# Two LSTM layers with routed networks: the first network in 15 and 7 vector operations, its work re-placed over the half steps

## The chip, the cores and the metric

One Trainium2 chip, one of its cores. The metric is device time in microseconds (us) for one execution of the kernel. The engines work side by side and each takes its instructions in program order: PE (TensorE, matmuls; its weight loads are listed as PEld), DVE (VectorE), ACT (ScalarE), POOL (GpSimd) and SP (SyncE, which issues DMAs). They wait for each other by semaphores. The granted TensorE clock is 1.00 in every row shown, that is 2.4 GHz.

## What is computed

x is 16 sequences x 128 steps x 128 features. Two blocks are added to it, one after the other. Each is an LSTM with 128 hidden units and a network applied to every step's output:

```python
def step(carry, xw_t):                       # both LSTMs, 128 steps one after the other
    preact = xw_t + prev_h @ Wh              # [16, 512]
    i, f, o, g = split(preact, 4)
    next_c = sigmoid(f) * prev_c + sigmoid(i) * tanh(g)
    next_h = sigmoid(o) * tanh(next_c)

# first network (routed)
normalized = sigmoid(scores / temperature)   # 8 cluster scores, 64 tile scores a token
gate = piecewise linear function of normalized through 8 knots
cluster = argmax(gate of the 8 clusters); tile = argmax(gate of the 8 tiles of that cluster)
comp = tanh(gelu(xf @ compress_w1 + b1) @ compress_w2 + b2)            # 2 numbers a token
hh   = relu(comp @ spline_w1[tile] + spline_b1[tile])                  # 16 numbers
mag  = hh @ spline_w2[tile] + spline_b2[tile]
y    = layernorm(xf + mag * directions[tile] * output_scale) * gamma + beta
x    = x + y
# second network
s = xf @ Win + bin;  h = relu(s[..., None] * W1 + b1);  g = sum(h * W2) + b2
x = x + g @ Wout + bout
```

## The kernel before, in words

The 128 steps are cut into 16 chunks of 8 steps; a chunk is 8 steps x 16 sequences = 128 tokens, so everything that is not recurrent works on 128x128 tiles. The program is unrolled into 20 rounds (`ROUNDS`). In a round r, layer 0 runs the 8 steps of chunk r, and layer 1 runs 18 steps behind (`lstm1_step`: its first two steps in a round belong to chunk r-3, the others to r-2). A round has 16 half steps, called halves here: the even ones are layer 0's steps, the odd ones layer 1's. Layer 0 runs in rounds 0 to 15, layer 1 from half 5 of round 2 to half 3 of round 18, so rounds 0, 1 and 16 to 18 have only one layer.

One half, with the names of the trace: PE adds h @ Wh to the preactivations in PSUM (L500, 12 matmuls with `h_high`, then 8 with `h_low`; the state is split into two 16-bit parts). ACT takes tanh of the four gates (L704). DVE multiplies (`mixed`, L940) and adds up the cell (`gates`, L947). ACT takes tanh of the cell (L708). DVE writes `h_high` (L953) and `h_now` (L958), and POOL subtracts them to `h_low` (L394). The next step of the same layer, two halves later, starts from these.

The rest is put in between by hand. Every engine's program calls `fill` at fixed places of each half, and the lists at the top (L43 to L70) say what goes where. On DVE the places of half k are (k, 0) between `mixed` and the cell, (k, 1) between the cell and `h_high`, (k, 2) and (k, 3) behind `h_now`. On ACT (k, 0) is between the gates' and the cell's tanh, and (k, 1) behind the latter. On POOL (k, 0) is ahead of `h_low` and (k, 1) behind it. On PE `fill(k)` comes behind the 20 recurrent matmuls of half k, `between` inside them. Since each engine works in order, an operation that waits holds up all that is behind it.

What the lists place, for the chunk c0 = r-1 whose layer 0 ended in the round before:
- scores on PE in half 0, tanh and gelu on ACT in half 1, then `route_step` on DVE: 23 steps (`ROUTE_AT`) that build a sigmoid, the piecewise linear gate by six operations a time (`calibrate`), the first largest by four (`first_of_largest`), once for clusters and once for tiles. POOL multiplies the two selections to `one_hot` (L413, `TILE_AT`), PE turns it (L621, `TURN_TILE_AT`), and PE gathers the tile's row with it (L533, `GATHER_AT`).
- `spline_step`: 9 steps on DVE (`SPLINE_AT`) and `bn_aggr` (`AGGREGATE_AT`), with POOL's power of -1/2 (L421, `RSTD_AT`), end in `x1_tok` (L1086), which PE turns (L640, `TURN_X1_AT`) for the input part of layer 1.
- the input parts x @ Wx of the coming chunk (L476): four pairs of fp32 matmuls for each layer (`L0_X_AT`, `L1_X_AT`; numbers from 16 on are halves of the next round).

And for the second network of the chunks r-3 and r-4: `ffn1_in` on PE, eight `relu` on ACT (L716, `RELU_AT`), eight `inner_sum` on DVE (L1043, L1046, `INNER_AT`), the last matmul `ps_d<-wout,inner` on PE (L590, `FFN1_END_AT`), and `o_tok` on DVE (L1103, `OUT_AT`), which adds what POOL kept in `x1_keep` (L429, `KEEP_AT`). The output is then stored by SP.

Of the kernel before, what the change touches and what calls it, by code (L numbers as in the profile page):

```python
# [123 lines left out]
def build(nc, io, out):  # L124
    with ExitStack() as ctx:
# [248 lines left out]
        def _(pool):  # L374
# [22 lines left out]
            def fill(r, half, after):  # L397
                p = r.parity
                c, cx = r - 1, r - 2
# [7 lines left out]
                if (half, after) == TILE_AT and c.real:  # L407

                    pool.wait_ge(route, c.count(ROUTE, ROUTE))
                    if not c.first:  # L410
                        pool.wait_ge(one_hot_ps_ready, c.count(1))
                    for copy in range(2):
                        hot = nc.gpsimd.tensor_tensor(  # L413
                            one_hot[:, NT * copy:NT * copy + NT].rearrange("p (c j) -> p c j", c=NC),
                            in_cluster[:, :].unsqueeze(2).to_broadcast([TOK, NC, TPC]),
                            in_local[:, :].unsqueeze(1).to_broadcast([TOK, NC, TPC]), ALU.mult)
                    hot.then_inc(one_hot_ready, 1)
# [4 lines left out]
                if (half, after) == KEEP_AT and cx.real:  # L422

                    if (r - 4).real:
                        pool.wait_ge(o_ready, (r - 4).count(1, 1))
                    if cx.first:
                        pool.wait_ge(ffn1_const_ready, 1)
# [734 lines left out]
```

## Time and profile before

| what | value |
|---|---|
| time of three runs | 355.35, 355.48 (median), 355.50 us |
| the profiled execution | 355.54 us, its span 353.7 us |
| PE busy | 294.2 us, 83% of the span |
| DVE busy | 284.6 us, 80% |
| ACT busy | 197.6 us, 56% |
| POOL busy | 92.5 us, 26% |
| DMA | 4.58 MB in all, 13 GB/s on the mean |

A row of a timeline or of a chain gives the start in us, the duration in us, the engine, the line, and what was written from what; "[0.60 <-X]" is the time the engine sat idle before it and what ended that. Times of a matmul's end are modelled, so starts are the surer numbers. A busy share near 80% on two engines does not say which of them sets the pace; that is read from what waits last in a stretch.

### The profile page before, as it was taken

How to read it: one execution, taken by the hardware profiler on the slowest of the kernel's cores; microseconds unless marked ns; L12 is line 12 of the kernel's file. 1: busy time of each engine (PE TensorE's matmuls, PEld its weight loads, DVE VectorE, ACT ScalarE, POOL GpSimd, SP SyncE). 2: the span in 40 equal slices, each digit the busy share in tenths (PEclk: the TensorE clock that was granted, in tenths of full speed). 3: DMA queues.
4: the chain of work that ended last, by engine and by line, in shares of the span. 5: the costliest groups of instructions: out<-in, count | busy, mean ns of one | idle time of the engine just before them, and what ended most of it. 6: DMA issues, size and time to landing. Idle time of an engine off the chain costs nothing.

```text
span 353.7 us, 14939 instructions
## 1 busy us (share of the span) xinstructions
PE 294.2 (83%) x5727; PEld 253.7 (72%) x5727; DVE 284.6 (80%) x1834; ACT 197.6 (56%) x859; POOL 92.5 (26%) x369
## 2 busy tenths in 40 slices
PE   5356789999999999999999999999999998766541
PEld 4344577879797878787878878797979786644430
DVE  3478677789888988898898989898988898876353
ACT  3423344566666666565656565666666665644444
POOL 2040214142323223322323231324132323221110
DMA  3310000000000000000000000000000000000000
GB/s 88 88 21 3 9 3 10 2 12 2 4 19 3 17 6 17 2 20 2 19 4 18 2 19 2 18 5 8 12 4 19 9 5 9 2 10 1 9 3 15
DMA packets 8256, 4.58 MB, mean 13 GB/s; under 512 B 2975, under 2 KB 7672, under 8 KB 8184
## 3 DMA queue, kind: packets, MB, share of 16 engines
q1 hardware_dynamic: 8024, 3.36, 3.7%
q8 instruction: 45, 0.74, 0.9%
q10 hardware_dynamic: 160, 0.27, 0.2%
q14 instruction: 27, 0.22, 0.2%
HBM read 2.57 MB, written 1.05 MB: 10 GB/s over the span
## 4 chain that ended last, share of the span: by engine, by line
DVE 44%; PE 26%; ACT 14%; POOL 6%; issue 6%; SPq 2%; DMA 1%; ACTq 0%; DVEq 0%
PE pre L500 17%; DVE mixed L940 8%; DVE gates L947 7%; PE pre L476 5%; ACT cell_tanh L708 5%; DVE h_high L953 5%; ACT gates L704 4%; DVE inner L1046 3%; ACT relus L716 3%; POOL rstd L421 3%; POOL one_hot L413 3%; DVE h_now L958 2%; DVE seg L984 2%; DVE gate_v L992 2%; DVE seg L988 2%
## 5 line engine op out<-in xcount | busy, mean ns | idle before, releaser
L500 PEld LDWEIGHTS pre<-h_high,whb 128*128 128x128 bf16 x3048 | 113.6, 107 | 66.8 <-DVE h_high L953 60.6
L500 PE MATMUL pre<-h_high,whb 128*128 128x16 f16 x3048 | 126.8, 177 | 31.6 <-DVE h_high L953 29.3
L394 POOL TENSOR_TENSOR h_low<-h_now,h_high 128x16 f16<-128x16 f32 x256 | 56.7, 221 | 238.7 <-DVE h_now L958 238.7
L708 ACT ACTIVATE cell_tanh<-gates 128x16 f32<-128x16 f32 x256 | 55.0, 215 | 91.7 <-DVE gates L947 87.8
L500 PE MATMUL pre<-h_low,whb 128*128 128x16 f16 x2032 | 95.6, 176 | 2.9 <-POOL h_low L394 2.9
L476 PE MATMUL pre<-x_t,wx 128*128 128x128 f32 x256 | 95.6, 485 | 1.0 <-ACT wx L674 0.6
L704 ACT ACTIVATE gates<-pre 128x64 f32<-128x64 f32 x256 | 55.1, 215 | 45.5 <-PE pre L500 38.5
L500 PEld LDWEIGHTS pre<-h_low,whb 128*128 128x128 bf16 x2032 | 74.9, 105 | 4.6 <-POOL h_low L394 4.3
L940 DVE SCALAR_TENSOR_TENSOR mixed<-gates 128x48 f32<-128x48 f32 x256 | 53.4, 209 | 26.3 <-ACT gates L704 20.3
L476 PEld LDWEIGHTS pre<-x_t,wx 128*128 128x128 f32 x256 | 63.7, 313 | 1.4 <-issue 0.7
L953 DVE TENSOR_TENSOR h_high<-mixed,cell_tanh 128x16 f16<-128x16 f32 x256 | 46.3, 181 | 19.4 <-ACT cell_tanh L708 14.0
L716 ACT ACTIVATE relus<-s,kb,kw 128x128 f32<-128x128 f32 x128 | 60.8, 482 | 0.0
L947 DVE SCALAR_TENSOR_TENSOR gates<-mixed 128x16 f32<-128x16 f32 x256 | 47.6, 186 | 5.8
L958 DVE TENSOR_TENSOR h_now<-mixed,cell_tanh 128x16 f32<-128x16 f32 x256 | 43.1, 168 | 0.0
L1046 DVE SCALAR_TENSOR_TENSOR inner<-relus,kw,inner 128x128 f32<-128x128 f32 x112 | 39.0, 348 | 1.0
L699 ACT ACTIVATE pre<-bias_q 128x256 f32<-128x256 f32 x62 | 22.7, 368 | 0.0
L590 PE MATMUL ps_d<-wout,inner 128*128 128x128 f32 x32 | 12.1, 483 | 4.5 <-DVE inner L1046 4.5
L621 PE MATMUL ps_b<-identb,one_hot 128*128 128x128 bf16 x16 | 4.2, 265 | 9.1 <-POOL one_hot L413 9.1
L590 PEld LDWEIGHTS ps_d<-wout,inner 128*128 128x128 f32 x32 | 8.1, 313 | 4.8 <-DVE inner L1046 4.8
L421 POOL TENSOR_TENSOR rstd<-var_eps,minus_half 128x1 f32<-128x1 f32 x16 | 9.5, 595 | 7.3 <-DVE var_eps L1078 7.3
L413 POOL TENSOR_TENSOR one_hot<-in_cluster,in_local 128x64 bf16<-128x64 f32 x32 | 8.7, 293 | 5.4 <-DVE in_local L1007 5.2
L621 PEld LDWEIGHTS ps_b<-identb,one_hot 128*128 128x128 bf16 x16 | 1.7, 104 | 10.3 <-issue 10.3
(165 smaller groups left out, 315.1 us busy)
## 6 DMA issues: line engine op xcount, KB each, us to landing
x_tok<-in_x SPq DMA_DIRECT2D x16, 64.0 KB
out_x<-o_tok SPq DMA_DIRECT2D x16, 64.0 KB
wh<-in_L_cond_Wh SPq DMA_DIRECT2D x2, 256.0 KB, 3.2
wx<-in_L_cond_Wx ACTq DMA_DIRECT2D x1, 256.0 KB, 3.9
wx<-in_L_cond_Wx SPq DMA_DIRECT2D x1, 256.0 KB, 4.1
beta<-in_L_ffn_norm_beta SPq DMA_DIRECT2D x1, 64.0 KB, 3.0
gamma<-in_L_ffn_norm_gamma SPq DMA_DIRECT2D x1, 64.0 KB, 3.7
table<-in_L_ffn_directions SPq DMA_DIRECT2D x2, 32.0 KB, 2.3
```

What stands on the lines that cost most here:

```text
L394: nc.gpsimd.tensor_tensor(h_low[l][p][:, now], h_now[l][:, :], h_high[l][p][:, now], ALU.subtract).then_inc(part_ready[l][1], 1)
L476: pe.matmul(bank, wx[l][:, g * D:(g + 1) * D], src[:, :], start=False, stop=False, skip_group_check=True)
L500: mm = pe.matmul(pre[l][p][:, q, s], whb[l][:, wp, g * D:(g + 1) * D], h_part_of(l, was, part, before), start=False, stop=True, skip_group ...
L699: nc.scalar.activation(pre[l][p][:, at].rearrange("d q s b -> d q (s b)"), bias_q[:, l, at].unsqueeze(2).to_broadcast([D, 2, TOK]), ACT.Id ...
L704: nc.scalar.activation(gates[l][:, IFO:IFO + 4], pre[l][c.parity][:, :, s], ACT.Tanh).then_inc(gates_ready[l], 1)
L708: nc.scalar.activation(cell_tanh[l][:, :], gates[l][:, CELL], ACT.Tanh, scale=0.5).then_inc(tanh_ready[l], 1)
L716: nc.scalar.activation(relus[:, j, :], s1[:, :], ACT.Relu, bias=kb1[:, j:j + 1], scale=kw1[:, j:j + 1]).then_inc(relus_ready, 1)
L940: nc.vector.scalar_tensor_tensor(out=mixed[l][:, :], in0=gates[l][:, IFO:IFO + 3], scalar=1.0, in1=gates[l][:, OPEN:CELL + 1:4], op0=ALU.a ...
L947: nc.vector.scalar_tensor_tensor(out=gates[l][:, CELL], in0=mixed[l][:, 2], scalar=0.5, in1=mixed[l][:, 1], op0=ALU.mult, op1=ALU.add).the ...
L953: nc.vector.tensor_tensor(h_high[l][c.parity][:, s * B:(s + 1) * B], mixed[l][:, 0], cell_tanh[l][:, :], ALU.mult).then_inc(part_ready[l][ ...
L958: nc.vector.tensor_tensor(h_now[l][:, :], mixed[l][:, 0], cell_tanh[l][:, :], ALU.mult).then_inc(h_ready[l], 1)
L1046: nc.vector.scalar_tensor_tensor(out=inner[:, :], in0=relus[:, j, :], scalar=kw2[:, j:j + 1], in1=inner[:, :], op0=ALU.mult, op1=ALU.add). ...
```

## The change

It does the following.
- The gate as a sum of clipped ramps (`bends`) on the tanh itself: 3 operations in place of 6, of 56 columns in place of 64, and no sigmoid. The selection of the cluster is folded into its use. `one_hot` is written by DVE in one operation of 128 columns; POOL only writes `in_cluster`. 15 operations in place of 23, and two of POOL's.
- The spline's constant goes into the sum's last column and the output scale into the table: 7 operations in place of 9. `var_eps` moves from DVE to POOL, ahead of the power, and both stand behind `h_low` of half 13.
- `x1_tok` has four buffers in place of a copy: POOL's `x1_keep` and `ffn1_const` go. `b2` is added in `inner_sum` 0, and `bout` by one more bf16 matmul behind L590; its row is loaded by one more DMA early in SP's queue.
- Nearly all places move, as in the diff. The second layer stays 18 steps behind.

```diff
-ROUTE = 23
-ROUTE_AT = [(1, 1), (1, 2), (1, 3), (2, 0), (2, 1), (2, 2), (2, 3), (3, 0), (3, 1), (3, 2), (3, 3), (4, 0), (4, 1),
-            (4, 2), (5, 0), (5, 1), (5, 1), (5, 2), (6, 0), (6, 1), (6, 1), (6, 2), (7, 0), (7, 1), (7, 1)]
-SPLINE_AT = [(9, 1), (9, 2), (9, 3), (10, 0), (10, 1), (10, 2), (11, 1), (12, 0), (12, 1)]
-AGGREGATE_AT = 11
-INNER_AT = [(12, 2), (13, 1), (13, 3), (14, 1), (15, 1), (16, 1), (17, 1), (18, 1)]
-OUT_AT = (4, 1)
-L0_X_AT = [10, 11, 12, 13]
-L1_X_AT = [15, 17, 18, 19]
+ROUTE = 14
+ONE_HOT = ROUTE
+ROUTE_AT = [(1, 1), (1, 2), (2, 1), (2, 1), (3, 1), (3, 1), (4, 1), (4, 1), (5, 1), (5, 1), (6, 1), (6, 1), (7, 1), (7, 1),
+            (8, 1), (8, 2), (9, 1)]
+SPLINE_AT = [(10, 1), (10, 1), (11, 1), (11, 2), (12, 1), (13, 1), (14, 1)]
+AGGREGATE_AT = 13
+INNER_AT = [(12, 2), (13, 2), (14, 2), (15, 1), (15, 2), (16, 1), (16, 2), (20, 2)]
+OUT_AT = (5, 2)
+L0_X_AT = [11, 12, 13, 14]
+L1_X_AT = [17, 18, 19, 20]
-FFN1_END_AT, TURN_X_AT, FFN1_IN_AT = 4, 5, [6, 7]
-TURN_TILE_AT, GATHER_AT, TURN_X1_AT = 8, 9, 14
-TANHS_AT, GELU_AT, X_T_AT, S1_AT = (1, 0), (1, 1), (5, 0), (7, 0)
-H_TOK_AT, TILE_T_AT, SPLINE_ROW_AT, X1_T_AT = (8, 0), (8, 0), (9, 0), (14, 0)
-RELU_AT = [(10, 0), (10, 1), (11, 0), (12, 0), (13, 0), (14, 0), (15, 0), (16, 0)]
-BIAS0_AT, BIAS1_AT = [(2, 1), (3, 1)], [(4, 1), (6, 1)]
+FFN1_END_AT, TURN_X_AT, FFN1_IN_AT = 5, 8, [6, 7]
+TURN_TILE_AT, GATHER_AT, TURN_X1_AT = 9, 10, 15
+TANHS_AT, GELU_AT, X_T_AT, S1_AT = (1, 0), (1, 1), (8, 0), (7, 0)
+H_TOK_AT, TILE_T_AT, SPLINE_ROW_AT, X1_T_AT = (8, 1), (9, 0), (10, 0), (15, 0)
+RELU_AT = [(11, 0), (12, 0), (12, 1), (13, 0), (14, 0), (14, 1), (16, 0), (20, 0)]
+BIAS0_AT, BIAS1_AT = [(2, 0), (3, 0)], [(5, 0), (6, 0)]
-TILE_AT, RSTD_AT, KEEP_AT, X_BETA_AT = (7, 0), (11, 0), (8, 1), (10, 1)
+CLUSTER_AT, RSTD_AT, X_BETA_AT = (5, 0), (13, 1), (15, 1)
...
-            sp.dma_start(bias3[:, :], row("L0_ffn_compress_b1").to_broadcast([3, CH])).then_inc(w_bias, 16)
+            sp.dma_start(bias3[:, 0:CH], row("L0_ffn_compress_b1").to_broadcast([3, CH])).then_inc(w_bias, 16)
+            sp.dma_start(bias3[:, CH:], row("L1_ffn_bout").to_broadcast([3, D])).then_inc(w_bias, 16)
...
+                if (half, after) == CLUSTER_AT and c.real:
+                    pool.wait_ge(route, c.count(ROUTE, 6))
+                    nc.gpsimd.tensor_scalar(in_cluster[:, :].rearrange("p (a c) -> p a c", a=2),
+                                            rank[:, :].unsqueeze(1).to_broadcast([TOK, 2, NC]), rank_m[:, 0:1], None,
+                                            ALU.is_equal).then_inc(cluster_ready, 1)
                 if (half, after) == RSTD_AT and c.real:
-                    pool.wait_ge(norm_step, c.count(4, 3))
+                    pool.wait_ge(norm_step, c.count(3, 2))
+                    nc.gpsimd.tensor_scalar(var_eps[:, :], mean_var[:, 1:2], 4.0 * EPS_LN, None, ALU.add).then_inc(var_ready, 1)
+                    pool.wait_ge(var_ready, c.count(1, 1))
                     nc.gpsimd.tensor_tensor(rstd[:, :], var_eps[:, :], minus_half[:, :], ALU.pow).then_inc(rstd_ready, 1)
...
                 if half == FFN1_END_AT and c2.real:
                     pe.wait_ge(inner_step, c2.count(HALF, HALF))
-                    pe.matmul(ps_d[:, 0:D], inner[:, :], wout2[:, :], start=True, stop=True).then_inc(ffn1_ps_ready, 1)
+                    pe.matmul(ps_d[:, 0:D], inner[:, :], wout2[:, :], start=True, stop=False, skip_group_check=True)
+                    pe.matmul(ps_d[:, 0:D], ones3[:, :], biasb[:, CH:], start=False, stop=True,
+                              skip_group_check=True).then_inc(ffn1_ps_ready, 1)
...
+                    done(nc.vector.tensor_scalar(table[:, C_DIR:], table[:, C_DIR:], scale2[:, :], None, ALU.mult))
...
                 if i == 0:
-                    ins = nc.vector.scalar_tensor_tensor(out=away3, in0=wide(src), scalar=float(KNOTS - 1), in1=knotwise(kpos),
+                    ins = nc.vector.scalar_tensor_tensor(out=away3, in0=wide(src), scalar=0.5 * (KNOTS - 1), in1=knotwise(kpos),
                                                          op0=ALU.mult, op1=ALU.subtract)
                 if i == 1:
-                    ins = nc.vector.tensor_tensor(seg3, away3, knotwise(slopes), ALU.mult)
+                    ins = nc.vector.scalar_tensor_tensor(out=seg3, in0=away3, scalar=0.0, in1=knotwise(bends),
+                                                         op0=ALU.max, op1=ALU.mult)
                 if i == 2:
-                    ins = nc.vector.tensor_tensor(seg3, seg3, knotwise(knots), ALU.add)
...
+                    dve.wait_ge(cluster_ready, c.count(1, 1))
+                    if not c.first:
+                        dve.wait_ge(one_hot_ps_ready, c.count(1))
+                    nc.vector.scalar_tensor_tensor(out=one_hot[:, :].rearrange("p (c j) -> p c j", c=2 * NC),
+                                                   in0=rank[:, :].unsqueeze(1).to_broadcast([TOK, 2 * NC, TPC]),
+                                                   scalar=rank_m[:, 1:2],
+                                                   in1=in_cluster[:, :].unsqueeze(2).to_broadcast([TOK, 2 * NC, TPC]),
+                                                   op0=ALU.is_equal, op1=ALU.mult).then_inc(one_hot_ready, 1)
...
-                    nc.vector.tensor_scalar(inner[:, :], relus[:, 0, :], kw2[:, 0:1], None, ALU.mult).then_inc(inner_step, 1)
+                    nc.vector.tensor_scalar(inner[:, :], relus[:, 0, :], kw2[:, 0:1], kb2[:, :], ALU.mult, ALU.add).then_inc(inner_step, 1)
...
                     dve.wait_ge(rstd_ready, c.count(1, 1))
-                    nc.vector.scalar_tensor_tensor(out=x1_tok[:, :], in0=centred[:, :], scalar=rstd[:, :],
+                    nc.vector.scalar_tensor_tensor(out=x1_tok[c.quarter][:, :], in0=centred[:, :], scalar=rstd[:, :],
                                                    in1=x_beta[c.parity][:, :], op0=ALU.mult, op1=ALU.add).then_inc(x1_ready, 1)
```

## Rows read from the trace of the kernel before

**Rows 1.** Windows by stretch: busy time and instruction count of each engine, clock, DMA.
```profile
28.68:46.25 17.57, 12.44 (x189) 9.98 (x189) 13.23 (x82) 6.37 (x30) 3.22 (x12) 1.00 0.02 5
176.77:195.48 18.71, 17.80 (x357) 15.59 (x357) 16.68 (x111) 11.87 (x53) 5.51 (x21) 1.00 0.04 11
```

**Rows 2.** Chain of waits, round 17, layer 1 alone: start, duration, engine, tile, line.
```profile
330.41 0.78 PE pre L500 x20
...
331.21 0.23 ACT gates L704
...
331.47 0.22 DVE mixed L940
...
331.71 0.18 DVE gates L947
...
332.17 0.19 DVE h_high L953
...
332.40 0.60 PE pre L500 x14
```

**Rows 3.** Timeline of PE's matmuls, round 9 and the start of round 10.
```profile
176.04 0.51 PE L500 MATMUL pre<-h_high,whb 128*128 128x16 f16 x12
...
178.34 0.51 PE L500 MATMUL pre<-h_high,whb 128*128 128x16 f16 x12
...
179.48 0.51 PE L500 MATMUL pre<-h_high,whb 128*128 128x16 f16 x12
...
180.06 0.78 PE L590 MATMUL ps_d<-wout,inner 128*128 128x128 f32 x2
...
181.79 0.49 PE L500 MATMUL pre<-h_high,whb 128*128 128x16 f16 x12
...
190.15 0.49 PE L500 MATMUL pre<-h_high,whb 128*128 128x16 f16 x12
...
193.73 0.49 PE L500 MATMUL pre<-h_high,whb 128*128 128x16 f16 x12
...
194.76 0.51 PE L500 MATMUL pre<-h_high,whb 128*128 128x16 f16 x12
```

**Rows 4.** Timeline of all engines, round 9, halves 8 and 9.
```profile
185.30 0.26 PE L621 MATMUL ps_b<-identb,one_hot 128*128 128x128 bf16 x1 [0.54 <-POOL one_hot L413]
...
186.53 0.45 POOL L429 TENSOR_TENSOR x_keep<-x_tok,ffn_const 128x128 f32<-128x128 f32 x1
...
186.66 0.35 DVE L947 SCALAR_TENSOR_TENSOR gates<-mixed 128x16 f32<-128x16 f32 x1
```

**Rows 5.** Timeline of all engines, round 9, halves 11 and 12.
```profile
189.56 0.17 DVE L1128 BATCH_NORM_AGGREGATE mean_var<-stats 128x2 f32<-128x6 f32 x1
...
190.00 0.59 POOL L421 TENSOR_TENSOR rstd<-var_eps,minus_half 128x1 f32<-128x1 f32 x1 [0.39 <-DVE var_eps L1078]
...
190.48 0.17 DVE L947 SCALAR_TENSOR_TENSOR gates<-mixed 128x16 f32<-128x16 f32 x1
...
190.71 0.35 DVE L1086 SCALAR_TENSOR_TENSOR x_tok<-centred,rstd,x_beta 128x128 f32<-128x128 f32 x1
...
190.98 0.17 DVE L953 TENSOR_TENSOR h_high<-mixed,cell_tanh 128x16 f16<-128x16 f32 x1
```

**Rows 6.** Groups of instructions by line: count, busy us, mean ns, idle before.
```profile
L1046 DVE SCALAR_TENSOR_TENSOR inner<-relus,kw,inner 128x128 f32<-128x128 f32 x112 | 39.0, 348 | 1.0
```

**Rows 7.** Chain of waits, the start.
```profile
3.17 0.46 SPq L323
...
7.74 3.73 DMA gamma<-in_L_ffn_norm_gamma
```

**Rows 8.** Timeline of all engines, round 18, after layer 1's last step.
```profile
344.31 0.17 DVE L958 TENSOR_TENSOR h_now<-mixed,cell_tanh 128x16 f32<-128x16 f32 x1
344.40 0.28 DVE L1103 TENSOR_TENSOR o_tok<-ps_d,x_keep 128x128 f32<-128x128 f32 x1
...
344.56 0.21 POOL L394 TENSOR_TENSOR h_low<-h_now,h_high 128x16 f16<-128x16 f32 x1 [1.76 <-DVE h_now L958]
```

More of the change, by code:

```diff
@@ L234, in build @@
         centred = sb("centred", [TOK, D])
-        x1_tok = sb("x1_tok", [TOK, D])
-        x1_keep = [sb(f"x1_keep{p}", [TOK, D]) for p in range(2)]
+        x1_tok = [sb(f"x1_tok{p}", [TOK, D]) for p in range(4)]
         x1_t = sb("x1_t", [D, TOK])
@@ L258, in build @@
         const_ready = sem("const_ready")
+        kb2_clear = sem("kb2_clear")
         pool_step = sem("pool_step")
@@ L406, in fill @@
                         nc.gpsimd.tensor_tensor(whb[1][:, 2], wh[1][:, :], whb[1][:, 1], ALU.subtract).then_inc(l1_w_ready, 1)
[L407 to L417, printed above, removed]
+                if (half, after) == CLUSTER_AT and c.real:
[3 more added lines that the diff above has]
+                                            ALU.is_equal).then_inc(cluster_ready, 1)
                 if (half, after) == RSTD_AT and c.real:
-                    pool.wait_ge(norm_step, c.count(4, 3))
+                    pool.wait_ge(norm_step, c.count(3, 2))
+                    nc.gpsimd.tensor_scalar(var_eps[:, :], mean_var[:, 1:2], 4.0 * EPS_LN, None, ALU.add).then_inc(var_ready, 1)
+                    pool.wait_ge(var_ready, c.count(1, 1))
                     nc.gpsimd.tensor_tensor(rstd[:, :], var_eps[:, :], minus_half[:, :], ALU.pow).then_inc(rstd_ready, 1)
[L422 to L427, printed above, removed]
-                    pool.wait_ge(x1_ready, cx.count(1, 1))
-                    nc.gpsimd.tensor_tensor(x1_keep[p][:, :], x1_tok[:, :], ffn1_const[:, :], ALU.add).then_inc(x1_kept, 1)
                 if (half, after) == X_BETA_AT and r.real:
@@ L565, in fill @@
                         if part == 0:
-                            pe.matmul(ps_a[:, SCORES:SCORES + CH], ones3[:, :], biasb[:, :], start=False,
+                            pe.matmul(ps_a[:, SCORES:SCORES + CH], ones3[:, :], biasb[:, 0:CH], start=False,
                                       stop=False, skip_group_check=True)
                     scored.then_inc(scores_ready, 1)
-                if half == 3 and r.k is None and r.n == 1:
-                    pe.wait_ge(w_ffn1, 224)
-                    pe.matmul(ps_d[:, 0:D], kb2[:, :].to_broadcast([M, TOK]), wout2[0:M, :], start=True, stop=False)
-                    pe.matmul(ps_d[:, 0:D], ones1[:, :], bout[:, :], start=False, stop=True).then_inc(const_ps_ready, 1)
                 if half == 1 and r.first:
@@ L724, in fill @@
                     prepare_lstm1(half)
-                if here == (4, 0) and r.k is None and r.n == 1:
-                    act.wait_ge(const_ps_ready, 1)
-                    nc.scalar.activation(ffn1_const[:, :], ps_d[:, 0:D], ACT.Identity).then_inc(ffn1_const_ready, 1)
                 if here in BIAS0_AT and (r.k is not None or r.n < CHUNKS - 1):
@@ new lines, in route_step @@
+                if n < 3:
+                    calibrate(tanhs[:, 0:NC], c, n)
+                elif n < 6:
+                    first_of_largest(0, n - 3)
+                elif n == 6:
+                    nc.vector.scalar_tensor_tensor(out=sel[:, :].rearrange("p (j c) -> p c j", j=TPC),
+                                                   in0=rank[:, :].unsqueeze(2).to_broadcast([TOK, NC, TPC]),
+                                                   scalar=rank_m[:, 0:1],
+                                                   in1=tanhs[:, NC:].rearrange("p (c j) -> p c j", c=NC),
+                                                   op0=ALU.is_equal, op1=ALU.mult).then_inc(route, 1)
+                elif n == 7:
```

157 lines of the change are left out of this document (65 added, 92 removed).

## The prediction, made before the changed kernel had run

> **What bounds the kernel now.** I read the windows first, then the chain of waits in a stretch with one layer, then PE's timeline. A round with both layers takes 18.71 us, PE busy 17.80 and DVE 16.68 of it [rows 1]: neither is far from full, and the share does not say which one paces. The single layer shows the bare loop [rows 2]. From the start S of a half's recurrent matmuls the gates' tanh begins 0.80 later, `mixed` 1.06, the cell 1.30, `h_high` 1.76, and the same layer's next S at 1.99. Two layers interleaved could so do a pair of halves in 1.99, a round in 15.9.
>
> Call S(k) the start of half k. In PE's rows [rows 3] a half that also holds a pair of fp32 matmuls takes 1.14 (S(3) 178.34 to S(4) 179.48) without a wait: 0.58 for the 20 recurrent ones, 0.57 for the pair. The half with the scores takes 1.03 (193.73 to 194.76). So eight halves with input parts, and the one of L590, are PE's. From these rows the round splits: S(1) to S(6) 5.75, S(6) to S(13) 8.36, S(13) to S(0) 3.58, S(0) to S(1) 1.03; sum 18.72. The middle part is the slow one: seven halves at 1.19, of which three hold an input part. What ends its waits: PE idle 0.54 for POOL's `one_hot`, the cell stretched to 0.35 beside `x_keep` (0.17 otherwise) [rows 4, 5], spline steps ahead of `mixed`, and the power on POOL ahead of `h_low`.
>
> **The change part by part, in a steady round.** I lay the new round out from the same durations. Operations at (k, 1) on DVE stand in the 0.46 between the cell and `h_high`, which is ACT's time; two small ones of 0.2 to 0.25, the second waiting for the first, just fill it. That holds for all pairs of route steps: 15 + 7 operations in place of 23 + 9 cost nothing there, and the old ones ahead of `mixed` go.
>
> *S(0) to S(6).* 1.03, then 1.14 in halves 1 to 4, 5.59 in all; `x_beta` (POOL, 0.5) now falls on the cell of half 0. Its price lies between nothing and the 0.18 that `x_keep` cost [rows 4]; I take 0.15, of which about 0.07 passes to PE. S(5) = 5.67, S(4) = 4.53. Now the last `inner_sum` stands at (4, 2), behind `h_now` of half 4, and L590 in half 5 waits for it. `h_high`(4) starts at S(4) + 1.78, the sum 0.17 later (0.09 for each of the two writes, as `h_now` to `o_tok` in [rows 8]), and it takes 0.35 [rows 6]: done at 6.82, PE at 6.88. PE wanted it at S(5) + 0.58 = 6.25 [rows 3]: a **new wait of 0.63**, with all recurrent matmuls of half 6 behind it on PE. It needn't wait before: the sum stood at (2, 1). Then 0.57, and the bf16 matmul of `bout` between nothing and 0.08 (the scores' half: 0.45 over six matmuls): I take 0.08. S(6) = 7.53, against 6.78 before: **+0.75**.
>
> *S(6) to S(13).* No wait for POOL's `one_hot`: DVE writes it by cell(8) + 0.09 + 0.35 = S(8) + 1.74. For 128 columns the bounds are 0.28 and 0.35, the two 128-wide forms in [rows 5, 8]; PE gets there at S(9) + 0.58, waits some 0.2, and S(10) is bound by the loop anyway. The odd layer's loop decides: S(7) = S(6) + 0.88 (0.58 and four small matmuls at 0.075), S(9) = S(7) + 2.02 (a turn matmul inside), S(11) = S(9) + 2.13, because `h_tok` at (8, 1) now delays the next gates' tanh on ACT by 0.12; then two PE halves of 1.14. Sum 7.31 against 8.36: **-1.05**.
>
> *S(13) to S(0).* The second new wait. cell(13) = S(13) + 1.37 (a `relu` of 0.39 at (12, 1) holds ACT 0.07 too long). From it: aggregate at 0.09, `centred` at 0.28 (it waits for the 0.17 of the aggregate [rows 5]), `h_high` 0.26 later at 0.54, `h_now` 0.63, `h_low` on POOL 0.25 later [rows 8] at 0.88, the next POOL instruction at 1.05. `var_eps` on POOL has no row: between nothing (it hides in the pipeline) and 0.21, the 128x16 form [rows 8]; I take 0.20. POOL's wait for its own result has none either: between nothing and 0.25, I take 0.15. The power starts at 1.40, lasts 0.59 [rows 5], DVE starts `x1_tok` 0.12 after its end (190.59 to 190.71), at 2.11. But DVE reached that place at cell(14) + 0.09, about 1.30: **DVE stands 0.8 us** in front of `h_high`(14), which starts at 2.38 instead of 1.66. Before, the power ran from before `h_low`, and `x1_tok` came 0.23 behind the cell [rows 5], about 0.14 late. Also PE now turns `x1_tok` in half 15, directly: its end 2.46, PE 0.06 later, 0.24 to 0.28 for half of an fp32 pair, so S(0) = cell(13) + 2.78. From S(13): 4.15 against 3.58: **+0.57**.
>
> Round: 7.53 + 7.31 + 4.15 = 18.99, against 18.72: +0.27, in the 12 rounds 4 to 15: **+3.2**.
>
> *The other rounds.* Start: one more DMA ahead of gamma in SP's queue, 0.46 + 0.05 [rows 7], and the first half with a turn of `raw` waits for gamma on PE: +0.5. Round 0: two more small operations where DVE is as late as PE, +0.25. Round 1, layer 0 alone, took 17.57 [rows 1] against 8 x 1.99 = 15.9; DVE's long route chain goes, the scaled table (0.25) comes: 16.4, -1.15. Rounds 2 and 3 have no L590 yet, so its wait is missing: by the same working about -0.9 together. Round 16, layer 1 alone: the route chain goes, but there the power costs 0.9 (DVE's wait, then ACT's copy of the turned tile ahead of the cell's tanh) and `o_tok` at (5, 2) makes PE wait 0.45 in half 6; net -0.15. Round 17: the latter, +0.35. End: in round 18 the last `relu` and `inner_sum` of chunk 14 come behind layer 1's last step. `o_tok` started at 344.40 [rows 8]; now: the relu ends near 344.6, 0.35 for the sum, 0.06, 0.78 for L590 [rows 3], 0.12: 345.9; +1.5, and one `bout` matmul more: +1.6. Outside steady rounds: +0.65.
>
> Sum: 355.54 (profiled execution, 0.06 above the median of the three runs) + 3.2 + 0.65 = **359.4**; less the 0.06, 359.3 on the median.
>
> The Trainium skill, SBUF — State Buffer, on the engine side of the ports, says that a VectorE instruction with two SBUF inputs contends with a GpSimd instruction that reads SBUF, and that the one that starts second blocks for the whole instruction. The trace agrees here [rows 4]: the cell, second to start, took 0.35 instead of 0.17 and ended just behind the POOL operation's end (187.01 against 186.98), as the rule has it. Were it to hold for every operation beside it, `x_beta` over half 0 would cost up to 0.5 in place of my 0.15; PE's slack takes 0.1 of it, and the round would be some 0.3 longer, the total near 363.
>
> **The rivals.**
> 1. *The two POOL costs without a row are nothing.* `var_eps` and POOL's wait for itself hide. This is the other side: `x1_tok` comes 0.35 earlier, in 15 rounds, -5.2: **354.2**, faster. It decides the sign where the two together cost less than about 0.1 us (3.9 / 15 = 0.26 below my 0.35). For it: POOL instructions follow each other at less than their length (`h_low` to the next at 0.17 for 0.21). Against: a wait stands between them here.
> 2. *One of the two waits is covered*, say PE finds the last `inner_sum` done because DVE runs ahead: 359.3 - 12 x 0.63 = **351.7**; with the power covered too (0.8 in 15 rounds), 339.7. Against it: PE's way to L590 in half 5 doesn't depend on half 4's `h_high`, DVE's way to the sum does.
> 3. *The waits cancel with other costs*: the same time within 0.2%, 354.8 to 356.2, between 1 and the forecast.
> 4. *Thinning doesn't do what it says*: DVE still delays the loops in the middle part, because pairs of waiting operations at (k, 1) overrun the 0.46. At 0.1 in each of 7 halves, 13 rounds: +9, **368**; `x_beta` blocking whole, 363, is the milder form.
>
> **How the numbers follow.** Forecast and its surroundings (356.3 to 362.5) 0.58; rival 1 0.15; rival 2 0.09; rival 3 0.08; rival 4 0.10. Faster by over 0.2%: 0.24; within 0.2% (0.7 us, what a measurement of this kernel can tell from no change): 0.08; slower: 0.68. The unknown POOL costs move the time by -5.2 and +1.7, each tenth of a microsecond in a round's length by 1.2 to 1.5. The range goes from 353.8, which takes in rival 1, to 364.0: it leaves out rival 2 and the worse half of 4. The likeliest case alone has 356.3 to 362.5.
>
> **What would show it.** Right: PE idle before L590 near 0.6 in every round from 4 on, released by DVE L1046's line; DVE idle 0.8 before `x1_tok`, released by the power; PE idle before the turn of `x1_tok`; no `one_hot` wait on the loop; S(6) to S(13) near 7.3; the middle halves near 1.0. Wrong: the power starting within 0.2 of the end of half 13's `h_low`, or rounds under 18.7. What would make it wrong is above all an error of 0.2 us in one of the three parts, times 12.

## The result, and the profile after

The changed kernel takes **365.94 us** (median of 4 runs, 365.75 to 366.20), the kernel before 355.42 on the same chip: ratio 1.0296, interval 1.0279 to 1.0314. It is slower, as forecast, but by 10.5 us instead of 3.8, and outside the range, whose upper end was 364.0. The profiled execution has a span of 364.2 us (before 353.7); the granted clock is 1.00 in both.

The page of the changed kernel: span, busy times, the engines' shares of the chain that ended last, and three groups (line, engine, operation, tiles, count | busy us, mean ns of one | idle before it, what ended it):

```profile
span 364.2 us, 14773 instructions
...
PE 293.8 (81%) x5739; PEld 259.7 (71%) x5739; DVE 274.5 (75%) x1677; ACT 207.7 (57%) x858; POOL 90.5 (25%) x352
...
PE 44%; DVE 33%; ACT 8%; issue 7%; POOL 5%; SPq 2%; DMA 1%; DVEq 0%; ACTq 0%
...
L572 PE MATMUL ps_d<-wout,inner 128*128 128x128 f32 x32 | 12.7, 501 | 13.3 <-DVE inner L1030 13.3
L624 PE MATMUL ps_b<-ident,x_tok 128*128 128x128 f32 x16 | 7.6, 475 | 14.5 <-DVE x_tok L1064 14.5
...
L1064 DVE SCALAR_TENSOR_TENSOR x_tok<-centred,rstd,x_beta 128x128 f32<-128x128 f32 x16 | 5.6, 351 | 11.4 <-POOL rstd L416 11.4
```

DVE does 157 instructions and 10.1 us less (before 284.6 us), and the kernel is slower. The lower groups say where to look. L572 is the last matmul of the second network (L590 before), L624 the turn of `x1_tok`, L1064 the write of `x1_tok`. In the kernel before the first and the last of these stood 4.5 and 1.1 us in all:

```profile
L590 PE MATMUL ps_d<-wout,inner 128*128 128x128 f32 x32 | 12.1, 483 | 4.5 <-DVE inner L1046 4.5
...
L1086 DVE SCALAR_TENSOR_TENSOR x_tok<-centred,rstd,x_beta 128x128 f32<-128x128 f32 x16 | 5.6, 352 | 1.1 <-POOL rstd L421 0.3
```

They are the two waits that the prediction called new. The wait that was to go [rows 4] is all but gone. PE's turn of `one_hot`, the group in the kernel before:

```profile
L621 PE MATMUL ps_b<-identb,one_hot 128*128 128x128 bf16 x16 | 4.2, 265 | 9.1 <-POOL one_hot L413 9.1
```
and in the changed one:

```profile
L605 PE MATMUL ps_b<-identb,one_hot 128*128 128x128 bf16 x16 | 4.2, 266 | 2.7 <-DVE one_hot L1015 0.8
```

Windows of the changed kernel, with the columns of [rows 1]: round 1 with one layer, and a steady round.

```profile
29.04:46.23 17.19, 10.49 (x184) 8.54 (x183) 11.94 (x73) 6.37 (x29) 3.51 (x12) 1.00 0.02 6
199.23:218.61 19.38, 17.77 (x359) 16.09 (x357) 16.12 (x103) 12.61 (x54) 5.40 (x20) 1.00 0.03 10
```

The steady round is 19.38 us (before 18.71 in [rows 1]), PE is busy for as long as before, DVE 0.56 less. What was added on these two is idle time. By stretches, between the same `h_high` in both traces:

| stretch | forecast | measured |
|---|---|---|
| start and round 0 | +0.75 | +0.36 |
| round 1 (layer 0 alone) | -1.15 | -0.38 |
| rounds 2 and 3 | -0.9 | -0.6 |
| rounds 4 to 15 | +3.2 | +8.5 |
| round 16 | -0.15 | +0.4 |
| round 17 | +0.35 | +0.5 |
| end | +1.6 | +1.7 |

The forecast column adds up to 3.7; its text had 0.65 for the parts outside the steady rounds where its own terms make 0.50. Measured: 10.5. Rounds 4 to 15 hold 5.3 of the 6.8 between them: 12 x 0.66 = 7.9, and 0.6 more in a few longer rounds and the change to round 16.

Timeline of the changed kernel, halves 4 to 6 of round 10 (start, duration, engine, line, operation, tiles, in brackets the idle time before and what ended it):

```profile
203.74 0.35 DVE L1030 SCALAR_TENSOR_TENSOR inner<-relus,kw,inner 128x128 f32<-128x128 f32 x1
...
204.14 0.80 PE L572 MATMUL ps_d<-wout,inner 128*128 128x128 f32 x2 [0.55 <-DVE inner L1030]
...
204.73 0.31 PE L573 MATMUL ps_d<-biasb,ones 128*128 128x128 bf16 x1
204.83 0.51 PE L487 MATMUL pre<-h_high,whb 128*128 128x16 f16 x12
```

PE stands 0.55 in front of L572, then L572 and L573 have to pass, and half 6's recurrent matmuls start at 204.83. The same view, halves 13 to 15:

```profile
213.64 0.18 DVE L933 SCALAR_TENSOR_TENSOR gates<-mixed 128x16 f32<-128x16 f32 x1
213.73 0.17 DVE L1104 BATCH_NORM_AGGREGATE mean_var<-stats 128x2 f32<-128x6 f32 x1
...
214.54 0.26 POOL L392 TENSOR_TENSOR h_low<-h_now,h_high 128x16 f16<-128x16 f32 x1 [1.12 <-DVE h_now L944]
...
214.78 0.22 POOL L414 TENSOR_SCALAR var_eps<-mean_var 128x1 f32<-128x1 f32 x1
...
215.08 0.57 POOL L416 TENSOR_TENSOR rstd<-var_eps,minus_half 128x1 f32<-128x1 f32 x1
...
215.76 0.35 DVE L1064 SCALAR_TENSOR_TENSOR x_tok<-centred,rstd,x_beta 128x128 f32<-128x128 f32 x1 [0.68 <-POOL rstd L416]
216.03 0.17 DVE L939 TENSOR_TENSOR h_high<-mixed,cell_tanh 128x16 f16<-128x16 f32 x1
...
216.16 0.48 PE L624 MATMUL ps_b<-ident,x_tok 128*128 128x128 f32 x1 [0.88 <-DVE x_tok L1064]
...
216.43 0.51 PE L487 MATMUL pre<-h_high,whb 128*128 128x16 f16 x12
```

`mean_var` is there at 213.90, but POOL takes it up only behind half 13's `h_low`, at 214.78. The power ends at 215.65, and both DVE (`x1_tok`, with half 14's `h_high` behind it) and PE (its turn, with half 0's matmuls behind it) have waited.

### The profile page after: what moved, and what is told of

Its sections match the earlier page's. It is cut to its first block, busy times and chain, and to the rows that moved or that the text cites. A ratio compares the mean times of both kernels' runs of the same rounds, so it can differ in the third digit from the quotient of the medians.

```text
span 364.2 us, 14773 instructions
## 1 busy us (share of the span) xinstructions
PE 293.8 (81%) x5739; PEld 259.7 (71%) x5739; DVE 274.5 (75%) x1677; ACT 207.7 (57%) x858; POOL 90.5 (25%) x352
## 3 DMA queue, kind: packets, MB, share of 16 engines
HBM read 2.57 MB, written 1.05 MB: 10 GB/s over the span
## 4 chain that ended last, share of the span: by engine, by line
PE 44%; DVE 33%; ACT 8%; issue 7%; POOL 5%; SPq 2%; DMA 1%; DVEq 0%; ACTq 0%
PE pre L487 24%; PE pre L463 7%; DVE mixed L926 6%; DVE gates L933 5%; ACT gates L688 4%; DVE h_high L939 4%; PE ps_d L572 3%; ACT cell_tanh L692 3%; DVE inner L1030 3%; POOL rstd L416 3%; PE ps_d L514 2%; DVE h_now L944 2%; PE ps_b L624 2%; PE ps_a L502 1%; DVE x_tok L1064 1%
## 5 line engine op out<-in xcount | busy, mean ns | idle before, releaser
L487 PEld LDWEIGHTS pre<-h_high,whb 128*128 128x128 bf16 x3048 | 120.6, 108 | 53.8 <-DVE h_high L939 47.3
L392 POOL TENSOR_TENSOR h_low<-h_now,h_high 128x16 f16<-128x16 f32 x256 | 61.7, 241 | 260.3 <-DVE h_now L944 260.3
L688 ACT ACTIVATE gates<-pre 128x64 f32<-128x64 f32 x256 | 56.2, 219 | 63.1 <-PE pre L487 52.4
L487 PEld LDWEIGHTS pre<-h_low,whb 128*128 128x128 bf16 x2032 | 76.0, 105 | 1.6
L939 DVE TENSOR_TENSOR h_high<-mixed,cell_tanh 128x16 f16<-128x16 f32 x256 | 44.3, 173 | 15.4 <-ACT cell_tanh L692 13.6
L572 PE MATMUL ps_d<-wout,inner 128*128 128x128 f32 x32 | 12.7, 501 | 13.3 <-DVE inner L1030 13.3
L624 PE MATMUL ps_b<-ident,x_tok 128*128 128x128 f32 x16 | 7.6, 475 | 14.5 <-DVE x_tok L1064 14.5
L572 PEld LDWEIGHTS ps_d<-wout,inner 128*128 128x128 f32 x32 | 8.0, 311 | 14.9 <-DVE inner L1030 14.9
L624 PEld LDWEIGHTS ps_b<-ident,x_tok 128*128 128x128 f32 x16 | 2.9, 182 | 16.2 <-DVE x_tok L1064 16.2
L1064 DVE SCALAR_TENSOR_TENSOR x_tok<-centred,rstd,x_beta 128x128 f32<-128x128 f32 x16 | 5.6, 351 | 11.4 <-POOL rstd L416 11.4
L738 ACT ACTIVATE x_t<-ps_b 128x128 f32<-128x128 f32 x16 | 4.4, 277 | 14.7 <-PE ps_b L624 14.7
```

The costliest lines, as they stand in the source:

```text
L392: nc.gpsimd.tensor_tensor(h_low[l][p][:, now], h_now[l][:, :], h_high[l][p][:, now], ALU.subtract).then_inc(part_ready[l][1], 1)
L487: mm = pe.matmul(pre[l][p][:, q, s], whb[l][:, wp, g * D:(g + 1) * D], h_part_of(l, was, part, before), start=False, stop=True, skip_group ...
L572: pe.matmul(ps_d[:, 0:D], inner[:, :], wout2[:, :], start=True, stop=False, skip_group_check=True)
L688: nc.scalar.activation(gates[l][:, IFO:IFO + 4], pre[l][c.parity][:, :, s], ACT.Tanh).then_inc(gates_ready[l], 1)
L939: nc.vector.tensor_tensor(h_high[l][c.parity][:, s * B:(s + 1) * B], mixed[l][:, 0], cell_tanh[l][:, :], ALU.mult).then_inc(part_ready[l][ ...
```

## The experiments

All are places in the lists at the top of the kernel, unless the diff shows otherwise. "The round" is the distance of `h_high` in half 0 of rounds 10 and 11, 18.72 before and 19.38 after; "the step into a half" is the distance of its `h_high` from that of the half before. Each ratio is against the kernel before on the same chip, which took 355.35 to 355.55. Differences in us are between medians, partly of different chips, so that 0.3 us is not to be told from none.

**1. The last sum early.**
```diff
-INNER_AT = [... (16, 2), (20, 2)]
+INNER_AT = [... (16, 2), (18, 2)]
-RELU_AT = [... (16, 0), (20, 0)]
+RELU_AT = [... (16, 0), (17, 1)]
```


> Changed kernel with the last relu at (17, 1) and the last inner_sum at (18, 2), that is half 2 in place of half 4. Theory (the sum behind half 4's h_now makes PE wait before L572): the idle of 0.64 before L572 goes from rounds 4 to 15, -7.7; in the tail the sum no longer comes behind the last step, -1.4; 365.9 - 9.1 = 356.8. Rival (PE's wait stands beside waits of the loops, which then end half 6): at most 0.2 a round, -2.4, and the tail: 362.1.

Measured: 360.35, ratio 1.0137 (1.0120 to 1.0154): -5.6 against the changed kernel, the round 19.07. That lies between the two expectations. Rounds 4 to 15 give 4.0 of it, and 1.6 comes from the end, behind layer 1's last step, where the sum no longer stands. The wait is real and costs, but its removal gives 0.31 a round where the idle row showed 0.55: S(0) to S(6) shrinks from 7.78 to 7.19, and S(6) to S(13) grows from 7.43 to 7.66. What PE meets next in half 6 is `ps_d`, still being read by `o_tok`: the group of PE's L514 in this kernel, with 4.2 us of new waits in 16 rounds (1.4 in the changed kernel).
```profile
L514 PE MATMUL ps_d<-h_high,win2b 128*128 128x128 f16 x48 | 8.0, 304 | 4.2 <-DVE o_tok L1079 4.2
```

**2. The power early.** POOL's `var_eps` and power go ahead of half 13's `h_low`.
```diff
-CLUSTER_AT, RSTD_AT, X_BETA_AT = (5, 0), (13, 1), (15, 1)
+CLUSTER_AT, RSTD_AT, X_BETA_AT = (5, 0), (13, 0), (15, 1)
```


> Changed kernel with var_eps and the power at (13, 0) on POOL, ahead of half 13's h_low. Theory (DVE and PE wait for the power): the power starts about 0.5 earlier and h_low of half 13 about 0.5 later, of which PE has slack; the idle before x_tok falls from 0.68 to 0.1 to 0.2, half 0's matmuls start 0.58 earlier. 14 rounds -8.1, round 1 and 16 -1.0 together: 356.8. Rival (h_low of half 13, now late, takes its place): gates of half 15 come 0.4 later and the gain is under 0.2 a round: 363.

Measured: 359.58, ratio 1.0115 (1.0100 to 1.0130): -6.4, the round 18.98. This too lies between theory and rival. Again the wait is real, and again only part of it (0.40 of 0.68) comes back: PE now stands 0.32 for `h_low`, as shown under 6. Round 1 stays at 17.18: there POOL was free before, and took `mean_var` up at once.

**3. x_beta in half 10.**
```diff
-CLUSTER_AT, RSTD_AT, X_BETA_AT = (5, 0), (13, 1), (15, 1)
+CLUSTER_AT, RSTD_AT, X_BETA_AT = (5, 0), (13, 1), (10, 1)
```


> Changed kernel with x_beta at (10, 1) as before, in place of (15, 1). Theory (x_beta stretches the cell of half 0 to 0.35, and half 1 to 2 takes 1.30 for 1.15): -0.15 in 14 rounds, given back in part where it stands beside half 11's cell, which has slack of an input part: -1.0 to -2.0, 364.4. Rival (the collision costs nothing, PE is the bound there anyway): 365.9.

Measured: 363.63, ratio 1.0230 (1.0215 to 1.0245): -2.3, the round 19.21. In the changed kernel's timeline the cell of half 0 ran beside `x_beta`:
```profile
217.73 0.45 POOL L424 TENSOR_TENSOR x_beta<-x_tok,beta 128x128 f32<-128x128 f32 x1
217.87 0.35 DVE L933 SCALAR_TENSOR_TENSOR gates<-mixed 128x16 f32<-128x16 f32 x1
```
The cell takes 0.35 for its usual 0.18, and the round gets back all of the 0.17: nothing of it was hidden in PE's slack. S(1) to S(2) falls from 1.30 to 1.20 and S(2) to S(3) from 1.22 to 1.14. Round 0, on the other hand, ends later than before the move (29.18 for 29.04).

**4. The sum and the power early together.** Edits 1 and 2.

> Changed kernel with both: the last inner_sum in half 2 and the power at (13, 0). Theory: the two waits lie in different parts of the round and add up, 365.9 - 9.1 - 9.1 = 347.7. Rival (one hides behind the other): no more than the better of the two alone, 356.

Measured: 354.06, ratio 0.9959 (0.9944 to 0.9974): -11.9, within 0.1 of 5.6 + 6.4, though short of the 347.7 expected, as each gives less than its idle row. The two waits lie in different places of the loop and pay separately; without them the changed kernel is faster than the one before. That PE now meets `o_tok` stands in its timeline:
```profile
199.52 0.28 DVE L1079 TENSOR_TENSOR o_tok<-ps_d,x_tok 128x128 f32<-128x128 f32 x1
...
199.86 0.50 PE L514 MATMUL ps_d<-h_high,win2b 128*128 128x128 f16 x3 [0.16 <-DVE o_tok L1079]
```

**5. x1_tok behind h_now.** DVE no longer waits for the power ahead of `h_high`(14), PE still for `x1_tok`.
```diff
-SPLINE_AT = [... (13, 1), (14, 1)]
+SPLINE_AT = [... (13, 1), (14, 2)]
```


> Changed kernel with x_tok (the last spline step) at (14, 2), behind h_high and h_now of half 14, in place of (14, 1). It separates the two waits for the power. If DVE's wait in front of h_high is the price (it delays layer 0's loop), nearly all of the 0.6 a round comes back, 357.5. If PE's turn of x_tok in half 15 is the later of the two (L624 starts at x_tok's end, and half 0's matmuls behind it), x_tok ends at the same moment and nothing changes: 365.9, with h_high of half 14 early and PE still idle 0.9 before L624.

Measured: 365.53, ratio 1.0288 (1.0273 to 1.0304), the same as the changed kernel; the round 19.34. The delay moved from half 14 (1.82 to 1.14) to half 15 (1.15 to 1.76). In this kernel's timeline `h_high` of half 14 no longer stands behind `x1_tok`, but PE does:
```profile
214.94 0.57 POOL L416 TENSOR_TENSOR rstd<-var_eps,minus_half 128x1 f32<-128x1 f32 x1
215.22 0.17 DVE L939 TENSOR_TENSOR h_high<-mixed,cell_tanh 128x16 f16<-128x16 f32 x1 [0.28 <-ACT cell_tanh L692]
...
216.06 0.47 PE L624 MATMUL ps_b<-ident,x_tok 128*128 128x128 f32 x1 [0.91 <-DVE x_tok L1064]
```
So the two waits on the power are one delay seen on two engines. Curing DVE's alone is worth nothing; the power has to end earlier.

**6. Four moves.** Edits 1, 2 and 3, and `o_tok` ahead of half 5's `h_high`.
```diff
-OUT_AT = (5, 2)
+OUT_AT = (5, 1)
```
Route step 9 goes from (5, 1) to (5, 2), to make room.

> The sum early and the power early as in the run with both (354.06), and further x_beta at (10, 1) and o_tok at (5, 1) in place of (5, 2), with route step 9 at (5, 2). Theory (after the sum is early, PE waits 0.25 for o_tok's release of ps_d in half 6, and the odd layer's loop carries it on): 0.3 a round from o_tok, 0.15 from x_beta, 12 to 14 rounds, and 0.4 each in rounds 16 and 17: 354.1 - 6.5 = 347.6. Rival (another loop is as late): only x_beta's 2.3, 351.8.

Measured: 347.89, ratio 0.9792 (0.9775 to 0.9808): faster than both kernels, the round 18.22. The three costs of placement and the new wait for `o_tok` make up 19.38 - 18.22 = 1.16 a round. What is left of the power stands in its timeline:
```profile
205.22 0.35 DVE L1058 SCALAR_TENSOR_TENSOR centred<-y,mean_var,gamma 128x128 f32<-128x128 f32 x1
205.27 0.38 POOL L414 TENSOR_SCALAR var_eps<-mean_var 128x1 f32<-128x1 f32 x1 [0.57 <-DVE mean_var L1104]
...
205.73 0.69 POOL L416 TENSOR_TENSOR rstd<-var_eps,minus_half 128x1 f32<-128x1 f32 x1
...
206.40 0.21 POOL L392 TENSOR_TENSOR h_low<-h_now,h_high 128x16 f16<-128x16 f32 x1
206.54 0.35 DVE L1064 SCALAR_TENSOR_TENSOR x_tok<-centred,rstd,x_beta 128x128 f32<-128x128 f32 x1 [0.21 <-POOL rstd L416]
...
206.66 0.38 PE L487 MATMUL pre<-h_low,whb 128*128 128x16 f16 x8 [0.32 <-POOL h_low L392]
```
Here the power makes `h_low` late instead: PE stands 0.32 in the middle of its recurrent matmuls.

**7. The same, route steps packed.** As 6, with the first 14 of the route's steps one to every place from (1, 1) to (4, 2), where the kernel before has its first 14: the same number of operations, not spread.
```diff
-ROUTE_AT = [(1, 1), (1, 2), (2, 1), (2, 1), (3, 1), (3, 1), (4, 1), (4, 1), (5, 1), (5, 2), (6, 1), (6, 1), (7, 1), (7, 1),
+ROUTE_AT = [(1, 1), (1, 2), (1, 3), (2, 0), (2, 1), (2, 2), (2, 3), (3, 0), (3, 1), (3, 2), (3, 3), (4, 0), (4, 1), (4, 2),
```


> The four moves, but with the first 14 route steps packed as before the change: (1, 1), (1, 2), (1, 3), (2, 0) and so on to (4, 2). It separates fewer operations from thin placing. If spreading matters, DVE delays the loops in halves 2 to 4, some 0.3 a round: 4 us above the four moves, 351.6. If only the count matters, the same time as the four moves, 347.6.

Measured: 354.42, ratio 0.9975 (0.9966 to 0.9985): +6.5 against 6, more than the 4 expected; 0.41 in each of rounds 4 to 15, and 1.05 in round 1. With the steps packed hardly anything is left of the gain over the kernel before, so the spreading carries it and not the lower count by itself. Windows of 7 (a steady round, then round 1):
```profile
194.77:213.40 18.63, 17.97 (x358) 16.08 (x359) 15.89 (x102) 12.47 (x54) 5.58 (x20) 1.00 0.04 10
29.25:47.47 18.22, 10.39 (x183) 8.54 (x183) 11.87 (x72) 6.38 (x29) 3.44 (x12) 1.00 0.02 5
```
and DVE's timeline in it, half 3:
```profile
197.83 0.34 DVE L998 SCALAR_TENSOR_TENSOR sel<-rank,rank_m,tanhs 128x64 f32<-128x64 f32 x1
198.03 0.20 DVE L926 SCALAR_TENSOR_TENSOR mixed<-gates 128x48 f32<-128x48 f32 x1
198.20 0.22 DVE L1004 TENSOR_REDUCE picked<-sel 128x8 f32<-128x64 f32 x1
198.34 0.17 DVE L933 SCALAR_TENSOR_TENSOR gates<-mixed 128x16 f32<-128x16 f32 x1
```
`sel` starts ahead of `mixed` and `picked` ahead of the cell, both on the recurrent path; the step into half 3 takes 1.58 for 1.15 in 6.

**8. Without the matmul of bout.** The changed kernel without L573; its output lacks `bout`.
```diff
-                    pe.matmul(ps_d[:, 0:D], inner[:, :], wout2[:, :], start=True, stop=False, skip_group_check=True)
-                    pe.matmul(ps_d[:, 0:D], ones3[:, :], biasb[:, CH:], start=False, stop=True,
-                              skip_group_check=True).then_inc(ffn1_ps_ready, 1)
+                    pe.matmul(ps_d[:, 0:D], inner[:, :], wout2[:, :], start=True, stop=True).then_inc(ffn1_ps_ready, 1)
```


> Changed kernel without the bf16 matmul that adds bout behind L572 (bout is left out of the result). Prediction's price 0.08 a round and once more at the end. The trace of the changed kernel shows 0.69 from L572's start to half 6's matmuls where 0.57 was seen before: 0.12 in 12 rounds, 364.4. If it hides behind the wait for o_tok or the loops: 365.9.

Measured: 364.21, ratio 1.0251 (1.0236 to 1.0266): -1.7, near the 364.4 expected. The step into half 6 goes from 1.93 to 1.83: the matmul costs 0.10 a round, forecast 0.08.

**9. The normalisation half a step earlier, on top of 6.**
```diff
-SPLINE_AT = [(10, 1), (10, 1), (11, 1), (11, 2), (12, 1), (13, 1), (14, 1)]
-AGGREGATE_AT = 13
+SPLINE_AT = [(10, 1), (10, 1), (11, 1), (11, 2), (12, 0), (13, 1), (14, 1)]
+AGGREGATE_AT = 12
-CLUSTER_AT, RSTD_AT, X_BETA_AT = (5, 0), (13, 0), (10, 1)
+CLUSTER_AT, RSTD_AT, X_BETA_AT = (5, 0), (12, 1), (10, 1)
```


> The version with four places moved, and on top of it the whole normalisation half a step earlier: the statistics of y2 between state and cell of half 12, their aggregate in half 12, the power on POOL behind half 12's h_low instead of ahead of half 13's. Theory: in the four-places version POOL's power (0.38 + 0.69) still makes half 13's h_low late, so that PE's h_low matmuls of half 14 stand 0.32 us, and DVE's x_tok stands 0.21 us; with POOL free by the time that h_low(13) is due both go, about 0.3 to 0.4 us in each of 15 rounds: 347.9 - 5 = 343. Rival: something else of the recurrence is late next (PE's x part of 0.78 us stands in the same stretch), and the statistics ahead of the cell delay the cell of half 12 by 0.1: 347 to 349.

Measured: 343.82, ratio 0.9675 (0.9661 to 0.9690): another -4.1. Its windows (a steady round, then round 1) and its timeline:
```profile
206.71:224.73 18.02, 17.70 (x358) 16.18 (x358) 16.09 (x101) 12.43 (x54) 5.52 (x20) 1.00 0.04 11
29.18:45.84 16.66, 10.39 (x183) 8.59 (x183) 11.95 (x72) 6.37 (x29) 3.23 (x12) 1.00 0.02 6
```
```profile
202.85 0.34 DVE L1058 SCALAR_TENSOR_TENSOR centred<-y,mean_var,gamma 128x128 f32<-128x128 f32 x1
202.90 0.73 POOL L416 TENSOR_TENSOR rstd<-var_eps,minus_half 128x1 f32<-128x1 f32 x1
...
203.60 0.22 POOL L392 TENSOR_TENSOR h_low<-h_now,h_high 128x16 f16<-128x16 f32 x1
...
204.00 0.35 DVE L1064 SCALAR_TENSOR_TENSOR x_tok<-centred,rstd,x_beta 128x128 f32<-128x128 f32 x1
```
The power ends at 203.63 between two `h_low`, and nothing waits for it. PE is busy for 17.70 of 18.02: what is left in the round is PE's own work. The gain a round, 0.17 to 0.19, is below the 0.3 to 0.4 expected, but round 1 gave 0.5 on top (17.17 to 16.66) and round 16 gave 0.7.

**10. The transfer of bout on ACT's queue**, in the changed kernel.
```diff
-            sp.dma_start(bias3[:, CH:], row("L1_ffn_bout").to_broadcast([3, D])).then_inc(w_bias, 16)
...
             act.dma_start(wx[0][:, :], io["L0_cond_Wx"]).then_inc(w_lstm0_x, 16)
+            act.dma_start(bias3[:, CH:], row("L1_ffn_bout").to_broadcast([3, D])).then_inc(w_bias, 16)
```


> The changed kernel with the transfer of bout issued on ACT's queue, behind the one of the first layer's wx, instead of on SP's queue ahead of the transfers of the second network's setup. Theory: the 0.36 us by which the first recurrence round ends late is that one transfer in SP's queue: 365.94 - 0.36 = 365.6, and the first round's end is back at 28.7. Rival: the lateness comes from the longer setup sums over the bias of 128 more columns on DVE, or from elsewhere: no change, 365.9, end of the first round at 29.0.

Measured: 365.65 (365.63 to 366.01), ratio 1.0292 (1.0276 to 1.0307). That is not to be told from the changed kernel by time. Its trace shows gamma issued 0.30 earlier (7.71 for 8.01) and landing after 3.96 for 3.80, so that half of it is lost in this profile. Round 0 ends at 28.92, not at the 28.7 of the theory. Experiment 11 shows the effect more clearly.

**11. 9 and 10 together.**

> Four places moved, normalisation half a step earlier and bout's transfer on ACT's queue together. If each gain adds up: 343 - 0.4 = 342.6. If the earlier normalisation brings nothing, 347.5.

Measured: 343.64 (343.48 to 343.76), ratio 0.9671 (0.9655 to 0.9687), the fastest of all, though 9 lies within its interval. The chain of waits at its start:
```profile
7.70 3.76 DMA gamma<-in_L_ffn_norm_gamma
...
11.51 0.37 PE ps_d L557
```
The same in the changed kernel:
```profile
8.01 3.80 DMA gamma<-in_L_ffn_norm_gamma
...
11.85 0.37 PE ps_d L558
```
PE's first turn of `raw` waits for gamma, and starts at 11.85 with bout ahead of it in SP's queue, at 11.51 without, which is where it stood in the kernel before, with gamma issued at 7.74 [rows 7]. In all ten kernels with bout in SP's queue it starts at 11.76 to 12.05; the rest of this spread is gamma's own time, 3.72 to 4.01.

## Why the prediction was right in direction and short in size

**What held.** The two new waits are where the prediction put them, with the releasers that it named: before L572 0.55 (forecast 0.63), before `x1_tok` 0.68 (0.8), before its turn on PE. Taken away, they give back 5.6 and 6.4, together 11.9, more than the whole loss (experiments 1, 2, 4). The gain is where it was put too: S(6) to S(13) shrank from 8.36 to 7.43.

**S(0) to S(6): 7.78, forecast 7.53.** This is the step that failed most, 0.25 in each of 12 rounds, by four terms of one sign. `x_beta` was taken at 0.15 of which 0.07 passes to PE, while the trace has 0.17 and experiment 3 shows all of it in the round, 0.10 in S(1) to S(2) and 0.08 in S(2) to S(3): that PE's slack would take part of it was wrong, and cost 0.1. A further 0.06 in S(1) to S(2) is not `x_beta`'s, as experiment 3 still has 1.20 there where the sum has 1.14; no run shows its cause. `h_high`(4) came at S(4) + 1.85 instead of 1.78; `sel`, which now compares as well, takes 0.33 in the place ahead of it, which is rival 4's overrun in small (argued from the timeline, no run isolates it). From the start of L572 to S(6) went 0.69 instead of 0.65: in experiment 8, without bout, it is 0.59, so bout is 0.10 (0.08 taken) and the fp32 pair 0.59 (0.57 taken). S(0) to S(1), 1.00 instead of 1.03, gave a little back.

**S(6) to S(13): 7.43, forecast 7.31.** S(6) to S(7) is 0.96, not 0.88, and the last two halves take 2.37, not 2.28 (S(11) to S(12) is 1.22 where a half with an input part was to take 1.14); between them S(7) to S(11) is 4.10, 0.05 less than forecast.

**S(13) to S(0): 4.17, forecast 4.15.** Here the sum held, in part because errors cancelled. `var_eps` took 0.22 and the wait for it 0.08, start to start 0.30 where 0.35 was taken; but `var_eps` starts 0.24 behind `h_low`, where 0.17 was taken. The working calls a `relu` 0.39 long; the traces have 0.48, and the cell came at S(13) + 1.38 all the same (1.37 forecast).

In all 19.38 instead of 18.99: 12 x 0.39 = 4.7 of the miss of 6.6. The prediction said that an error of 0.2 in one part, times 12, would be what makes it wrong; it did not see that all three parts would err to the same side, by 0.25, 0.12 and 0.02. The range reached 4.7 above the forecast, and the steady rounds alone used that up; nothing was left for the others.

**Round 1: -0.38, forecast -1.15.** A step was left out. The wait for the power also stands in round 1, with layer 0 alone, and the sum has no term for it there. The timeline of the changed kernel in round 1:
```profile
42.60 0.35 DVE L1058 SCALAR_TENSOR_TENSOR centred<-y,mean_var,gamma 128x128 f32<-128x128 f32 x1
42.66 0.38 POOL L414 TENSOR_SCALAR var_eps<-mean_var 128x1 f32<-128x1 f32 x1 [0.62 <-DVE mean_var L1104]
43.12 0.59 POOL L416 TENSOR_TENSOR rstd<-var_eps,minus_half 128x1 f32<-128x1 f32 x1
43.83 0.35 DVE L1064 SCALAR_TENSOR_TENSOR x_tok<-centred,rstd,x_beta 128x128 f32<-128x128 f32 x1 [0.55 <-POOL rstd L416]
```
From the `h_high` of half 12 to that of half 14 it takes 2.61 instead of the loop's 1.99 [rows 2]; in experiment 9, without that wait, round 1 is 16.66, near the 16.4 of the forecast.

**Rounds 16 and 17.** They came 0.5 and 0.2 above their terms. The costs that the sum had in them were about right: experiment 6 gives back 0.40 against 4 in each, for `o_tok` (0.45 and 0.35 taken), and in round 16 the power gives back 0.29 in experiment 2 and 0.72 from 6 to 9 (0.9 taken). With these costs, a net -0.15 needs some 1.5 from the route chain's end in round 16, and the round shows some 1.0 (an estimate from the same numbers): that gain was taken too high.

**Start: +0.36, forecast +0.75.** The transfer of bout cost 0.3 in SP's queue, not 0.51: the row taken was that of a longer one. From the turn of `raw` to the end of round 0 it is 17.19 (29.04 - 11.85), before 17.17, but that is two effects that cancel. The step from the `h_high` of half 10 to that of half 12 is 0.21 shorter, 2.72 for 2.93, and the other steps are 0.23 longer together, near the 0.25 taken for the two more small operations. The shorter step is the absence of `x_beta`: it takes 2.72 in all seven kernels with `x_beta` at (15, 1), and 2.92 or 2.93 in all six with it at (10, 1). The sum had no term for that.

**The rivals.** 1 fell: POOL's two costs are not nothing. 2 fell: neither wait was covered. 3 fell with them. 4 fell as the main cause, although its 368 is nearer to the result than 1 to 3 and than the forecast: S(6) to S(13) is 0.12 over its forecast in seven halves, where 4 has 0.1 in each, and packing the same steps costs 6.5 (experiment 7). That its number came near is luck. Its milder form, `x_beta` blocking the cell, is true in kind, at 0.17 and not at the 0.5 that it was priced with.

The Trainium skill, SBUF — State Buffer, section on the two separate sides of SBUF, says that of a VectorE instruction with two SBUF inputs and a GpSimd instruction that reads SBUF the second to start waits for the whole of the first. Two pairs of rows agree: the cell beside `x_beta` ends at 218.22, just behind `x_beta`'s 218.18, and `var_eps` beside `centred` takes 0.38 instead of 0.22 and ends at 43.04, behind 42.95. The power doesn't show it whole: it starts 0.05 behind `centred` in experiment 9, and takes 0.73, 0.16 above its 0.57, with 0.29 of `centred` still to run.

## What to carry to other kernels

- An idle row's length is not what curing the wait gives: here 0.55 and 0.68 of idle came to 0.31 and 0.40 a round, since the next releaser (`o_tok`, `h_low`) stood close behind. Ask of each wait what is late next, and of two waits on one result (5) whether they are one.
- Fewer operations are worth what their places make of them. The same change is 3.0% slower or 3.2% faster (experiment 9) than the kernel before by the places of a few steps: give a slow POOL result (here 1.15 us from the end of `mean_var` to that of the power in round 1, with POOL free) its full length before the first engine asks for it, and finish the operand of a PE instruction a half ahead of PE.
- In a sum that is multiplied by a number of rounds, an error of a few hundredths in each part adds up. Give the range the case in which all of them have the same sign.
